# A graph layer kernel on one core: where the look-up's eviction stands in the step, and how three masks are cut

### Which function is being tuned?

```python
# x: 50000 x 128; src, dst: 12500 edge ends, the edges sorted by dst
def edge_layer(x):                                  # L0
    m = relu(concat([x[src], x[dst]], 1) @ W_edge + b_edge)
    neigh = segment_sum(m, dst, n_nodes)
    return relu(((1 + eps) * x + neigh) @ W1 + b1) @ W2 + b2

def graph_conv(feat, W, b):                         # L1, three times with relu
    deg_out = clip(segment_sum(ones, src, n_nodes), 1)
    deg_in  = clip(segment_sum(ones, dst, n_nodes), 1)
    h = (feat * deg_out[:, None] ** -0.5) @ W
    return segment_sum(h[src], dst, n_nodes) * deg_in[:, None] ** -0.5 + b

x = layernorm(x + edge_layer(x))
x = layernorm(x + relu(graph_conv(relu(graph_conv(relu(graph_conv(x, C1, c1)), C2, c2)), C3, c3)))
```

### Which lines change?

ACT evicts a look-up in the same step in which PE makes it, and DVE sums it in the next step, so each look-up's way is one step shorter. DVE's mask `cont` is made by one operation of 128 columns in each step, where before one operation of 1792 columns made it for 14 steps. `above` is made in two halves of 896 columns in two successive steps, each with its own count on the semaphore, and the two masks of `at_hi` in two successive steps, one each; both begin a step earlier than before, and `hi_bc` is loaded a step earlier.

```diff
--- before.py
+++ after.py
@@ -713,12 +713,12 @@
                              ).then_inc(s_dst[i % 2], 16)
 
             def load_src(i):
-                wait(sp, s_above, i)
+                wait(sp, s_above, 2 * i)
                 sp.dma_start(src_bc[:, :], ids_dram[0:1, i * CH + 1:(i + 1) * CH + 1].to_broadcast([T, CH])
                              ).then_inc(s_src, 16)
 
             def load_hi(i):
-                wait(sp, s_athi, i)
+                wait(sp, s_athi, 2 * i)
                 sp.dma_start(hi_bc[:, :], hi_dram[0:1, i * CH:(i + 1) * CH].to_broadcast([T, CH])).then_inc(s_hi, 16)
 
             load_dst(0)
@@ -750,7 +750,7 @@
                     for i in range(CHUNKS):
                         if t == max(0, look_at(i * BODY) - 6):
                             load_src(i)
-                        if t == pick_at(i * BODY) - 4:
+                        if t == pick_at(i * BODY) - 5:
                             load_hi(i)
                 loads(at, q, t)
                 for m, start in enumerate(STARTS):
@@ -970,7 +970,7 @@
                 if t == CONST_AT + 1:
                     dve.wait_ge(S("p_b1d"), 1)
                     V.tensor_tensor(b1d[:, :], b1c[:, :], end_bank[:, 0:1], ALU.subtract).then_inc(S("v_b1d"), 1)
-                for n in looks_of(t - 2):
+                for n in looks_of(t - 1):
                     dve.wait_ge(S("a_looked"), n + 1)
                     V.tensor_scalar(looked[:, n % SLOTS, 0:P + 1], looked[:, n % SLOTS, 0:P + 1], float(LO),
                                     look_bank(n)[:, P + 1:P + 2], ALU.min, ALU.add, accum_out=found[:, n:n + 1]
@@ -985,14 +985,11 @@
                 if t == 4:
                     sorted_steps()
                 if t % BODY == 0 and t < T:
-                    i = t // BODY
-                    dve.wait_ge(s_dst[i % 2], (i // 2) * 16 + 16)
-                    V.tensor_tensor(cont[:, i * CH:(i + 1) * CH].rearrange("p (t f) -> p t f", f=P),
-                                    dst_bc[i % 2][:, :].rearrange("p (t f) -> p t f", f=P),
-                                    first_bc[:, i * BODY:(i + 1) * BODY].unsqueeze(2).to_broadcast([P, BODY, P]),
-                                    ALU.is_equal)
+                    dve.wait_ge(s_dst[t // BODY % 2], (t // BODY // 2) * 16 + 16)
                 if t < T:
                     i, k = t // BODY, t % BODY
+                    V.tensor_scalar(col(cont, t), dst_bc[i % 2][:, k * P:(k + 1) * P], first_bc[:, t:t + 1], None,
+                                    ALU.is_equal)
                     last = V.tensor_scalar(col(same, t), dst_bc[i % 2][:, k * P:(k + 1) * P], cols[:, 1, t:t + 1],
                                            None, ALU.is_equal, ALU.add, accum_out=own[:, t:t + 1]
                                            )
@@ -1009,19 +1006,22 @@
                 if t == HIST_END + 1:
                     table()
                 for i in range(CHUNKS):
-                    if t == look_at(i * BODY) - 1:
-                        dve.wait_ge(s_src, i * 16 + 16)
-                        if i >= 2:
-                            dve.wait_ge(s_look, (i - 1) * BODY)
-                        V.tensor_scalar(above[i % 2][:, :], src_bc[:, :], before[:, 0:1], None, ALU.is_ge
-                                        ).then_inc(s_above, 1)
-                    if t == pick_at(i * BODY) - 1:
-                        dve.wait_ge(s_hi, i * 16 + 16)
-                        if i >= 2:
-                            dve.wait_ge(S("p_picked"), (i - 1) * BODY)
-                        V.tensor_scalar(at_hi[i % 2][:, 0, :], hi_bc[:, :], part[0:T, 1:2], None, ALU.is_equal)
-                        V.tensor_scalar(at_hi[i % 2][:, 1, :], hi_bc[:, :], part[0:T, 3:4], None, ALU.is_equal
-                                        ).then_inc(s_athi, 1)
+                    for h in range(2):
+                        if t == max(4, look_at(i * BODY) - 2 + h):
+                            if h == 0:
+                                dve.wait_ge(s_src, i * 16 + 16)
+                                if i >= 2:
+                                    dve.wait_ge(s_look, (i - 1) * BODY)
+                            part_ = slice(h * CH // 2, (h + 1) * CH // 2)
+                            V.tensor_scalar(above[i % 2][:, part_], src_bc[:, part_], before[:, 0:1], None, ALU.is_ge
+                                            ).then_inc(s_above, 1)
+                        if t == pick_at(i * BODY) - 2 + h:
+                            if h == 0:
+                                dve.wait_ge(s_hi, i * 16 + 16)
+                                if i >= 2:
+                                    dve.wait_ge(S("p_picked"), (i - 1) * BODY)
+                            V.tensor_scalar(at_hi[i % 2][:, h, :], hi_bc[:, :], part[0:T, (1, 3)[h]:(2, 4)[h]], None,
+                                            ALU.is_equal).then_inc(s_athi, 1)
                 if t == LOOK_END + 1:
                     rows_of_tables()
                 if t == T + 1:
@@ -1044,7 +1044,7 @@
             act.wait_ge(S("v_reach"), 1)
 
             def prep(t):
-                for n in looks_of(t - 1):
+                for n in looks_of(t):
                     act.wait_ge(s_look, n + 1)
                     wait(act, s_looked, n - SLOTS + 1)
 
@@ -1085,14 +1085,14 @@
                     nc.tensor.matmul(hist[0:T, :], zeros[:, 0:T], zeros[:, :], start=False, stop=True).then_inc(s_pe, 1)
                 for n in looks_of(t):
                     i, cs = n // BODY, slice(n % BODY * P, (n % BODY + 1) * P)
-                    pe.wait_ge(s_above, i + 1)
+                    pe.wait_ge(s_above, 2 * i + (1 if n % BODY < BODY // 2 else 2))
                     wait(pe, s_looked, n - LOOKS + 1)
                     nc.tensor.matmul(look_bank(n), above[i % 2][:, cs], step_lo[:, :], start=True, stop=False)
                     nc.tensor.matmul(look_bank(n), above[i % 2][:, cs], step_hi[:, :], start=False, stop=True
                                      ).then_inc(s_look, 1)
                 for n in picks_of(t):
                     i, cs = n // BODY, slice(n % BODY * P, (n % BODY + 1) * P)
-                    pe.wait_ge(s_athi, i + 1)
+                    pe.wait_ge(s_athi, 2 * i + 2)
                     if n == 0:
                         pe.wait_ge(S("v_tab"), 1)
                     wait(pe, s_picked, n - n % PICK_STEP)
```

### What does the profiler show before the change?

One profiled execution on the slowest core, in us unless ns is written; L12 is line 12 of the kernel. 1 busy time (PEld: TensorE's weight loads), 2 busy tenths in 40 slices (PEclk: granted clock), 3 DMA queues, 4 the chain that ended last, 5 costly groups with the idle time before them and its releaser, 6 DMA issues.

```text
span 963.6 us, 23890 instructions
## 1 busy us (share of the span) xinstructions
PE 821.7 (85%) x6260; PEld 723.6 (75%) x6260; DVE 745.8 (77%) x4197; ACT 662.1 (69%) x2096; POOL 578.6 (60%) x605
## 2 busy tenths in 40 slices
PE   0798988989989897899998999998887788888880
PEld 0697987888879796788887898896766676766660
DVE  4898988989889887777776777776998887777771
ACT  0365756666656686888897767666876678887871
POOL 3777655646555600777772777754777777775132
PEclk9999989999999999999999999999899999999995
DMA  3433334444334223566665667765545445555431
GB/s 89 139 116 118 118 100 121 129 120 132 114 123 125 69 81 107 170 190 186 192 201 158 181 190 202 197 186 161 161 138 147 131 133 167 186 179 166 152 113 40
DMA packets 119302, 137.93 MB, mean 143 GB/s; under 512 B 21264, under 2 KB 107501, under 8 KB 119172
## 3 DMA queue, kind: packets, MB, share of 16 engines
q1 hardware_dynamic: 100356, 98.57, 32.7%
q0 software_dynamic: 18816, 37.85, 15.2%
HBM read 79.09 MB, written 57.97 MB: 142 GB/s over the span
## 4 chain that ended last, share of the span: by engine, by line
PE 63%; DVE 20%; ACT 5%; issue 5%; DMA 3%; SPq 1%; POOL 1%; ACTq 0%; DVEq 0%; POOLq 0%
PE bank L381 11%; PE bank L383 9%; PE bank L371 7%; PE bank L589 7%; PE bank L579 5%; PE bank L1101 4%; ACT dhT L397 3%; PE bank L501 3%; PE bank L492 3%; DVE zout L436 2%; PE bank L365 2%; PE bank L588 2%; PE bank L479 2%; DMA gx<-u_dram,idx 2%; DVE dst L419 2%
## 5 line engine op out<-in xcount | busy, mean ns | idle before, releaser
L790 POOL DMA_INDIRECT gx<-in_x,idx x196 | 202.0, 1030 | 120.8 <-DVE res L543 81.2
L790 POOL DMA_INDIRECT gx<-u_dram,idx x196 | 185.0, 944 | 91.1 <-issue 45.0
L381 PE MATMUL bank<-Ix,drT 128*128 128x129 f32 (+1 forms) x784 | 160.2, 286 | 32.7 <-ACT dhT L397 18.0
L381 PEld LDWEIGHTS bank<-Ix,drT 128*128 128x128 f32 (+1 forms) x784 | 118.5, 191 | 50.6 <-ACT dhT L397 46.2
L383 PE MATMUL bank<-W2x,dhT 128*128 128x129 f32 (+1 forms) x784 | 151.9, 275 | 0.0
L419 DVE BATCH_NORM_STATS2 dst<-bank 128x6 f32<-128x128 f32 x392 | 90.7, 287 | 78.8 <-PE bank L383 76.4
L816 POOL DMA_INDIRECT out<-same,idx x98 | 96.4, 983 | 74.8 <-SPq L465 47.3
L790 POOL DMA_INDIRECT gx<-y_dram,idx x98 | 92.5, 944 | 74.9 <-DMA y_dram<-yo 45.3
L411 ACT ACTIVATE zout<-zout,drs 128x128 f32<-128x128 f32 x392 | 126.9, 388 | 0.0
L579 PE MATMUL bank<-same,gx 128*128 128x128 f32 x588 | 118.8, 286 | 6.3 <-DMA gx<-u_dram,idx 6.3
L598 DVE SCALAR_TENSOR_TENSOR aggT<-cont,aggT,bank 128x128 f32<-128x128 bf16 x294 | 99.4, 338 | 27.5 <-PE bank L579 22.4
(11 more groups left out here) (216 smaller groups left out, 2192.3 us busy)
## 6 DMA issues: line engine op xcount, KB each, us to landing
xin<-in_x SPq DMA_DIRECT2D x130, 192.0 KB, 2.8
out<-zout SPq DMA_DIRECT2D x130, 192.0 KB
y_dram<-yo SPq DMA_DIRECT2D x98, 128.0 KB
u_dram<-uo SPq DMA_DIRECT2D x196, 64.0 KB
dst_bc<-ids_dram SPq DMA_DIRECT2D x7, 896.0 KB
yd<-y_dram SPq DMA_DIRECT2D x98, 64.0 KB
src_bc<-ids_dram SPq DMA_DIRECT2D x7, 686.0 KB
gx<-in_x,idx POOLq DMA_INDIRECT x196
```

The lines of the kernel that those rows point to most:

```text
L381: nc.tensor.matmul(g.out[0:w, k * DC:(k + 1) * DC], drT[:, b, k * w:(k + 1) * w], Ix[:, :], start=True, stop=False)
L790: return nc.gpsimd.indirect_dma_start(to, None, table, bass.IndirectOffsetOnAxis(ap=idx[:, column, n:n + 1], axis=0))
```

### How fast was the old version?

| what | before |
|---|---|
| median of three executions (all) | 967.85 us (967.85, 962.01, 967.9) |
| profiled execution, its own time / span | 965.31 us / 963.6 us |
| busy over the span: PE, DVE, ACT, POOL | 821.7, 745.8, 662.1, 578.6 us |
| chain that ended last, by engine | PE 63%, DVE 20%, ACT 5%, issue 5%, DMA 3% |
| 60 to 100 us (hist steps): PE, DVE busy of 40 us, granted clock | 36.09, 37.24, 0.96 |
| 100 to 140 us: the same | 36.00, 36.24, 0.91 |
| 180 to 220 us (pick steps): the same | 36.65, 33.86, 1.00 |
| 260 to 300 us: the same | 36.52, 33.20, 0.96 |

### What was predicted before the run?

The prediction took PE to pace undisturbed pick steps and DVE to become the hist steps' pacer. Gains of 17, 3 and 1 to 2 us, less 5, left about 16 us off 967.85: 952 us, between 943 and 962.

### Faster or slower?

The kernel now needs 2.8% less time.

The changed kernel takes 938.01 us (four runs, 936.75 to 938.95) against 965.38 us before (four runs), a ratio of 0.9718 with a 95% interval of 0.9677 to 0.9759: 27 us less. The forecast was 952 us, between 943 and 962, worked out from a time before of 967.85 us.

What follows compares the result with a forecast made beforehand.

Steps and rivals of the forecast that it cites:

- I take off 5, since the clock already dips to 0.91 where PE is busiest: Edge phase: 5 us deducted from the summed gain, for the clock's dips and small waits coming back elsewhere.
- the later steps: Edge phase after the hist steps: PE's waits for DVE's look-up sums go nearly altogether, a gain of 17 us.
- the hist steps: Hist steps: some 8 us of PE's waits go, the 33 steps give back about 5, a gain of 3 us.
- the dearer mask: Edge phase: `cont` costs DVE up to 0.14 us more a step, free in pick steps, about 5 us in hist steps.
- `cont`'s first chunk: Start of the edge phase: together with the 4.8 us of waits for `above`, a gain of 1 to 2 us.
- The strongest way to the other side: Most steps: DVE, not PE, paces and PE's waits only show it; dearer masks then bring about 975 us.

### Why the forecast had the side right and the size wrong

**The cause of the 27 us.** PE holds its look-ups in two PSUM banks, and look-up n waits until DVE has summed look-up n-2. The sum used to come two steps behind PE. In a step with two look-ups the second one then needs a sum that DVE gives only in its next step, and the step after it has the same wait. Of the 18 waits, 25.5 us, fifteen lay at the eight double steps and the steps behind them; the other three, 1.07, 0.44 and 0.41 us, lay at steps 35, 43 and 88. Moving eviction and sum one step earlier, with all masks left as they were, took the kernel from 964.19 to 939.31 us, ratio 0.9745 (0.9709 to 0.9781), against 0.9718 (0.9677 to 0.9759) for the whole change. Cutting the masks alone gave 0.9963 (0.9938 to 0.9987) and left 25.0 us of those waits in place. With eighteen double steps in place of eight the kernel before became 31 us slower and had 36 waits in place of 18; the changed kernel with the same eighteen rose by 4 us. This part of the forecast, the place and reason of most of the waits and that they vanish, was right.

**The step that failed: "I take off 5, since the clock already dips to 0.91 where PE is busiest".** With 17 us for the later steps, 3 for the hist steps and 1 to 2 at the start, this deduction left 16 us; the spans of the profiled executions differ by 28.6. Its part on small waits held: PE's waits for DVE's `res` grew from 3.5 to 9.1 us. Its part on the clock was read the wrong way round. The clock stood at 0.91 from 100 to 140 us, where PE was busy for 36.00 of 40 us, and at 1.00 from 180 to 220 us, where PE was busy for 36.65: it was lowest where PE was least busy of the four stretches read. The windows of the kernel before (PE, PEld, DVE, ACT, POOL busy, then granted clock, DMA share, GB/s):

```profile
80.00:83.00 3.00, 0.09 (x2) 0.12 (x2) 3.00 (x17) 0.99 (x3) 2.58 (x2) 1.00 0.29 87
83.00:87.00 4.00, 4.00 (x22) 3.74 (x22) 2.23 (x12) 0.84 (x3) 2.96 (x4) 0.59 0.18 49
...
120.00:124.00 4.00, 2.51 (x21) 2.19 (x20) 3.30 (x8) 2.35 (x7) 2.76 (x2) 1.00 0.21 60
124.00:132.00 8.00, 6.50 (x33) 6.19 (x34) 5.82 (x33) 2.70 (x8) 2.10 (x3) 0.57 0.51 156
...
281.00:285.00 4.00, 3.52 (x17) 2.96 (x18) 1.86 (x12) 0.29 (x1) 1.49 (x2) 0.59 0.25 70
```

and of the kernel after:

```profile
60.00:140.00 80.00, 76.39 (x639) 71.07 (x637) 79.91 (x474) 54.12 (x174) 52.41 (x54) 1.00 0.44 131
140.00:180.00 40.00, 37.81 (x328) 35.42 (x327) 39.22 (x214) 28.92 (x91) 24.91 (x26) 1.00 0.44 133
180.00:300.00 120.00, 120.00 (x1055) 113.81 (x1055) 116.84 (x664) 86.09 (x266) 75.60 (x75) 1.00 0.44 131
```

Before, PE stood 2.96, 2.99 and 2.19 us at a look-up and the clock was then, or by then, at about half level (the lower one, 1.2 GHz) for some microseconds. Summed as window length times what is missing from 1.00, that is 4 x 0.41 + 8 x 0.43 + 4 x 0.41 = 6.7 us of PE's time. What it cost can be read for two of the three drops. The second fell on a hist step in which PE has no gap, and that step took 5.77 us where a plain one takes 2.98:

```profile
125.67 0.42 PE L498 MATMUL bank<-bsplit,ones 96*128 96x256 bf16 x1
...
131.44 0.31 PE L498 MATMUL bank<-bsplit,ones 96*128 96x256 bf16 x1
```

The third fell on the pair of steps with the wait of 2.19 us. The pair took 11.93 us; an undisturbed one takes 9.19, and with its first wait longer by 1.08 (2.19 against 1.11) it would have taken 10.27. That makes 2.8 and 1.7 us. After, PE works without a gap from 180 to 300 us and the clock stays at 1.00. So between these two executions the clock was a gain of 4.5 to 6.7 us that came with the waits' end, where the forecast had put a loss into its 5 us. With only the order changed the edge phase showed no drop either. How much the clock gives in other executions isn't shown: of 26 executions of the kernel before, the four with a mean granted clock of 0.970 took 962.65 to 964.94 us and the three with 0.980 took 964.37 to 965.38, so by the mean clock of a whole execution a lower clock wasn't slower. The Trainium skill, "TensorE: Matmul & The Clock Gate", says in its section "What's actually happening" that "the default state is throttled, and activity releases the throttle"; by that rule fewer gaps of PE mean fewer drops, and these traces agree. Not every wait was followed by a drop: a gap of 2.58 us at 325 us in the kernel before was not.

**The terms of the sum.** The sizes were short, too. The later steps were put at 17 us, two thirds of the recorded waits, and gave 21.4, of which moving eviction and sum alone gave 17.5 and the cut of the masks, for which the forecast had nothing here, 3.9 more. An undisturbed pair of steps shrank by 2.67 us (9.19 to 6.52), more than the 2.34 us of its two recorded waits, and pairs into which a long mask or a half clock fell by up to 5.4. The hist steps were put at 3 us, 8 of waits less 5 for the dearer mask, and gave 7.2: 10.4 from moving eviction and sum, less 3.2 for the masks. There, too, the waits, 8.9 us as recorded, were worth more than their length, since two of the three drops of the clock fell there: the steps about the double one at step 16 took 15.3 us and now 11.0, those about the one at step 27 took 19.4 and now 14.3. `cont`'s first chunk was to bring 1 to 2 us at the start; nothing came, and step 5 began 1.4 us later than before. At the start PE had waited 1.81 us for ACT's first eviction and not for the mask, and does so after the change.

**The dearer mask.** It was put at up to 0.14 us of DVE time a step more, giving back 5 us in the hist steps, where DVE becomes the pacer. DVE's timeline after, one operation in successive hist steps:

```profile
97.78 0.33 DVE L538 SCALAR_TENSOR_TENSOR aggT<-cont,aggT,bank 128x128 f32<-128x128 bf16 x1
...
100.96 0.33 DVE L538 SCALAR_TENSOR_TENSOR aggT<-cont,aggT,bank 128x128 f32<-128x128 bf16 x1
...
104.15 0.33 DVE L538 SCALAR_TENSOR_TENSOR aggT<-cont,aggT,bank 128x128 f32<-128x128 bf16 x1
```

DVE is busy for 79.91 of the 80 us from 60 to 140 us, and the plain hist step grew from 2.98 us to 3.10 at first and 3.19 later, so DVE is the pacer there and the give-back is real. One operation has a duration of 0.277 us, close to the forecast's 0.28, but overlaps its neighbours, and the step grew by only 0.12 to 0.21 us. Making `cont` by chunk again, with all else changed, won 2.6 us in the hist steps, where 5 were forecast, lost 3.3 us in the pick steps, where DVE has idle time for the short operations and PE stood up to 1.44 us behind a long one, and came to 938.21 us: no difference. The cut of the masks is a wash once the order is right. The Trainium skill, "VectorE: DVE Perf Modes", section "Mode 2×_2P — use both read ports for one tensor", says that a float32 `tensor_scalar` can read at double rate and a float32 `tensor_tensor` can't. These traces agree: over 1792 float32 columns the `tensor_tensor` took 2018 ns (on 128 partitions) and the `tensor_scalar` 1170 (on 98). `cont` tile by tile is a `tensor_scalar`, so the faster rate makes up for a part of what fourteen short operations cost more than one long one; how large a part no run shows.

**The strongest way to the other side,** that DVE paces most steps and PE's waits only show it (975 us), fell with the kernel in which only eviction and sum were moved: DVE had the same operations to do, and the time fell by 25 us (964.19 to 939.31). DVE was busy while PE waited, but it was then doing work of the same step that PE didn't need yet.

### What carries over to other kernels?

When one engine waits for a result of another in a software pipeline, count how many steps the return takes against the number of buffers, and do so for the fullest step, not the average one: here two banks and a return of two steps were enough for one look-up a step and failed at each of eight steps with two. A consumer that is busy during the wait isn't thereby the pacer; look whether the work that it is doing is what the waiter needs. And a long wait of TensorE can cost more than its length, since its clock may be at the lower level when it starts again: here one hist step without any gap took 5.77 us in place of 2.98.

### What did the runs show of the hardware?

The granted clock was at half level after some gaps of PE and not after others of like length: a gap of 2.19 us at 279 to 281 us was followed by half clock, and one of 2.58 us at 325 to 327 us was not. Even the same gap is not always followed by it: the wait of 1.72 us at step 50 was followed by a window at 0.57 in the kernel before with only ACT's eviction moved a step earlier (202 to 206 us), and by one at 1.00 in the kernel before itself (203 to 207 us). After the gap of 4.54 us in the changed kernel with eighteen double steps (314 to 319 us) it stood at 0.59 from 316 to 320 us and at 0.56 from 320 to 324. What decides between the cases stays open here. At half clock the eight picks of a step took 1.82 us in place of 1.03.
